# Scaling the blocks of a weight on GpSimd in place of VectorE

### Which function is being tuned?

```python
def nf4_quantize(w):
    blocks = w.reshape(-1).reshape(n_blocks, 64)
    scalers_1 = jnp.max(jnp.abs(blocks), axis=1)
    ...
    scaled = (blocks / scalers_1[:, None]).reshape(-1)
    idx = jnp.argmin(jnp.abs(scaled[:, None] - NF4), axis=-1)
    ...
w1, w2, w3 = nf4_roundtrip(weight1), nf4_roundtrip(weight2), nf4_roundtrip(weight3)
a = jnp.einsum('bsd,fd->bsf', x, w1)
b = jnp.einsum('bsd,fd->bsf', x, w2)
return jnp.einsum('bsf,df->bsd', jax.nn.silu(a) * b, w3)
```

### Which lines change?

The multiply by the inverse peaks moves from VectorE to GpSimd for all units but the first. All eleven are put into GpSimd's program behind its constants and ahead of its attention work. Each waits for the reciprocals of its part of the peaks, and VectorE waits for each before it clips the unit. Some names of semaphores that nothing uses are also dropped.

```diff
+    def peaks_for(u):
+
+        w, q = u // 4, u % 4
+        return min(n for n, part in enumerate(PEAKS) if part[0] == w and part[2] >= UB * (q + 1)) + 1
+
+    def scale(eng, u):
+        w, q = u // 4, u % 4
+        part = wn[w][:, UNIT * q:UNIT * (q + 1)].rearrange("p (n e) -> p n e", e=QB)
+        by = rpeak[:, w, UB * q:UB * (q + 1)].unsqueeze(2).broadcast_to([P, UB, QB])
+        return eng.tensor_tensor(part, part, by, ALU.mult)
...
         nc.gpsimd.memset(ones[:], 1.0).then_inc(const_b, 1)
+        for u in range(1, UNITS):
+            pool.wait_ge(inverted, peaks_for(u))
+            scale(nc.gpsimd, u).then_inc(scaled, 1)
...
             dve.wait_ge(peak_done, n + 1)
-            step(nc.vector.reciprocal(rpeak[:, w, lo:hi], peak[:, w, lo:hi]))
+            nc.vector.reciprocal(rpeak[:, w, lo:hi], peak[:, w, lo:hi]).then_inc(inverted, 1)
 
         def prepare(u):
             w, q = u // 4, u % 4
             part = wn[w][:, UNIT * q:UNIT * (q + 1)]
-            by = rpeak[:, w, UB * q:UB * (q + 1)].unsqueeze(2).broadcast_to([P, UB, QB])
-            step(nc.vector.tensor_tensor(part.rearrange("p (n e) -> p n e", e=QB),
-                                         part.rearrange("p (n e) -> p n e", e=QB), by, ALU.mult))
+            if u == 0:
+                dve.wait_ge(inverted, 1)
+                step(scale(nc.vector, 0))
+            else:
+
+                dve.wait_ge(scaled, u)
 
             nc.vector.tensor_scalar(part, part, -1.0, None, ALU.max).then_inc(clipped, 1)
```

More of the change, by code:

```diff
@@ L184, in weights_block @@
     edge_set = sem("edge_set")
+    inverted = sem("inverted")
+    scaled = sem("scaled")
     diag_set = sem("diag_set")
@@ L602, in head_attention_block @@
                  + [splits[:, SK * D * i:SK * D * (i + 1)] for i in range(3)] + [vst[:].rearrange("p k d -> p (k d)")])
-        names = ("w_in const_ln x_in cx_read xr_in xr_read out_done out_store ln_stat ln_var ln_rstd ln_done "
-                 "mrow_in mrow_read mall_in mcol_pe mcol_set msrc_set q_pe q_act q_mul q_pool q_store v_pe v_dve vt_ready a_pe max_done "
+        names = ("w_in const_ln x_in xr_in out_done out_store ln_stat ln_var ln_rstd ln_done "
+                 "mrow_in mrow_read mall_in mcol_pe mcol_set msrc_set q_pe q_act q_pool v_pe v_dve vt_ready a_pe max_done "
                  "nm_a nmp_done nm_pe nm_act b_pe exp_done av_pe av_act t_pe t_a t_done o_pe dch plch vt_zero vcopy "
```

### What did one profiled run look like?

One profiled execution on the slowest core, in us unless ns is written; L12 is line 12 of the kernel. 1 busy time (PEld: TensorE's weight loads), 2 busy tenths in 40 slices (PEclk: granted clock), 3 DMA queues, 4 the chain that ended last, 5 costly groups with the idle time before them and its releaser, 6 DMA issues.

```text
span 1463.1 us, 22978 instructions
## 1 busy us (share of the span) xinstructions
PE 1333.5 (91%) x8985; PEld 764.0 (52%) x9014; DVE 999.3 (68%) x1517; ACT 649.9 (44%) x941; POOL 224.8 (15%) x424
## 2 busy tenths in 40 slices
PE   5798878898988889987999999999999999999998
PEld 2344422222222223222767767776777777777776
DVE  8989578778787887785586856743457545475353
ACT  4677447777777777785263111122111321112210
POOL 2013133434334243321000000000000000000000
PEclk9999979999999999996999999999999999999999
DMA  6302212332334232231743311000020000111000
GB/s 191 114 18 63 74 50 70 116 97 76 104 93 132 84 102 70 88 105 58 257 154 119 105 63 58 2 30 1 23 66 1 30 1 1 53 35 30 2 1 30
DMA packets 78037, 101.21 MB, mean 69 GB/s; under 512 B 14679, under 2 KB 51647, under 8 KB 77927
## 3 DMA queue, kind: packets, MB, share of 16 engines
q1 hardware_dynamic: 75879, 99.43, 21.6%
q0 software_dynamic: 2048, 0.27, 0.1%
HBM read 78.07 MB, written 21.34 MB: 68 GB/s over the span
## 4 chain that ended last, share of the span: by engine, by line
PE 40%; DVE 8%; DMA 1%; issue 1%; ACT 1%; POOL 1%; POOLq 0%; DVEq 0%; SPq 0%; ACTq 0%
PE double L1743 13%; PE double L1757 11%; PE double L1769 6%; PE double L1822 3%; PE double L1790 3%; PE double L1779 3%; PE double L1809 1%; PE double L1727 1%; DVE stats L1930 1%; DMA x_early<-scr_x 1%; DVE hid L1977 1%; DVE gate L1975 1%; DVE x_early L1946 1%; DMA out_x<-x_early 1%; POOL rstd L1916 1%
## 5 line engine op out<-in xcount | busy, mean ns | idle before, releaser
L1019 ACT ACTIVATE prob<-level,head_scale 128x512 f32<-128x512 f32 x512 | 319.6, 681 | 94.4 <-PE level L935 92.9
L1333 DVE TENSOR_REDUCE nmx<-level 128x2 f32<-128x1024 f32 x256 | 305.2, 1220 | 77.9 <-PE level L925 77.9
L1855 ACT ACTIVATE th<-double 128x512 f32<-128x512 f32 x96 | 53.9, 561 | 384.4 <-PE double L1743 222.7
L935 PE MATMUL level<-stacks 59*128 59x512 f16 x512 | 176.3, 392 | 25.2 <-ACT prob L1019 25.2
L925 PE MATMUL level<-stacks 57*128 57x512 f16 x512 | 149.9, 396 | 11.3 <-DVE nmx L1333 10.6
L1743 PE MATMUL double<-x_parts,f0w 128*128 128x256 f16 x1408 | 156.6, 274 | 1.6 <-PEq L519 1.6
L1743 PE MATMUL double<-x_parts,f1w 128*128 128x256 f16 x1408 | 155.2, 273 | 0.0
L372 PE MATMUL level<-prob,x_parts 128*128 128x448 bf16 (+1 forms) x527 | 121.1, 383 | 31.8 <-ACT prob L324 17.2
L935 PEld LDWEIGHTS level<-stacks 59*128 59x128 f16 x512 | 40.5, 93 | 209.6 <-ACT prob L1019 166.7
L1743 PEld LDWEIGHTS double<-x_parts,f0w 128*128 128x128 bf16 x1408 | 138.4, 98 | 20.4 <-issue 2.3
L1743 PEld LDWEIGHTS double<-x_parts,f1w 128*128 128x128 bf16 x1408 | 137.5, 98 | 18.1 <-issue 0.3
(11 more groups left out here) (235 smaller groups left out, 1824.6 us busy)
## 6 DMA issues: line engine op xcount, KB each, us to landing
stacks<-scr_q SPq DMA_DIRECT2D x64, 96.0 KB
stacks<-scr_k SPq DMA_DIRECT2D x64, 96.0 KB
hid<-in_f1w1t SPq DMA_DIRECT2D x8, 704.0 KB, 6.3
hid<-in_f1w2t SPq DMA_DIRECT2D x8, 704.0 KB, 4.3
inputs<-in_x SPq DMA_DIRECT2D x8, 512.0 KB, 7.3
scr_q<-splits SPq DMA_DIRECT2D x16, 256.0 KB, 2.4
scr_k<-splits SPq DMA_DIRECT2D x16, 256.0 KB, 2.1
xres<-in_x SPq DMA_DIRECT2D x8, 512.0 KB, 6.6
```

The source lines that it names most:

```text
L935: nc.tensor.matmul(pB[n % 2], Ks[rows, g, j // 2, P * c:P * (c + 1)], Qs[rows, g, j // 2, :], start=True, stop=True).then_inc(s["b_pe"], 1)
L1019: nc.scalar.activation(prob[:, c, j, :], pB[(64 * b + 16 * g + 4 * c + j) % 2], ACT.Exp, scale=hscale[:, 5:6]).then_inc(s["exp_done"], 1)
L1333: nc.vector.tensor_reduce(nmx[:, g % 2, :, half, tt], pA[(32 * b + 8 * g + u // 2) % 2], AX.X, ALU.max, negate=True).then_inc(s["max_done" ...
L1855: y = nc.scalar.activation(th[:, 0:m, :], src[:, 0:m, 0:S], ACT.Tanh, scale=0.5 / XS)
```

### How fast was the old version?

| what | value |
|---|---|
| median of 3 runs | 1461.63 us (1460.28 to 1463.44) |
| profiled execution | 1464.9 us, span 1463.1 us |
| TensorE busy | 1333.5 us (91%) |
| VectorE busy | 999.3 us (68%) |
| ScalarE busy | 649.9 us (44%) |
| GpSimd busy | 224.8 us (15%) |
| mean granted TensorE clock | 0.974 |

### What did the forecast say?

VectorE was taken to bound the first 80 us of the weights stage, TensorE from about 80 us on. Terms 17 + 2 + 3 - 6.5 gave about 15.5 us longer: 1477 us, range 1463 to 1493 us.

### Did it help?

New time over old: 1.0086, so slower.

With the change the kernel takes 1474.83 us (median of 4 runs, 1471.90 to 1476.51) against 1461.92 us before (median of 4, 1460.28 to 1463.44): 12.9 us longer, a ratio of 1.0086 with a 95% interval of 1.0067 to 1.0106. The profiled execution after took 1471.9 us, span 1470.1 us; it is the shortest of its four, so a comparison of the two traces shows less of the loss than the medians do. The kernel before was run again beside the experiments, at 1463.1 us (median of twelve executions; a thirteenth, at 7278 us, is left out), and their ratios are to these runs.

A forecast was written before the change was run, and what follows sets the result against it.

The forecast's parts named there:

- VectorE loses 0.65 us for each GpSimd us under comparisons: Weights stage: about 26 of GpSimd's estimated 39 us of multiplies fall under VectorE's comparisons, which costs 17 us.
- Unit 1's wait: Start of the weights stage: unit 1 waits for its scaling on GpSimd, 3.6 against 1.62 us, costing 2 us.
- The displaced mask rows: GpSimd's mask-row preparation, about 5 us, now stands behind the scaling and collides with VectorE too, costing 3 us.
- The multiplies of units 2 to 5 save 6.5 us: Only these fall where VectorE is the limit, saving about 6.5 us; from about 80 us TensorE sets the pace.
- The rival: GpSimd's multiplies fit under VectorE's reductions and evictions, comparisons stay near 4.64 us: about 1454 us; faster by over 0.2%: 0.08.

### Why was the prediction right, and where its terms were off?

The kernel became 12.9 us slower; 15.5 us had been forecast, at 1477 us for 1474.8 measured. The main cause is the one named ahead: VectorE's comparisons and clips in SBUF do not run while GpSimd's multiplies do, and the multiplies were put where VectorE sets the pace. That the size came so near is in part luck: GpSimd's multiplies were shorter than forecast and each of their microseconds dearer, and some of the loss was given back later, which had been ruled out. When GpSimd made the eleven multiplies of a tile that nobody read, while VectorE still made its own, the kernel took 1481.2 us, 18 us more than before. When GpSimd's multiplies were cut to one block of 22, with all waits in place, it took 1454.6 us, some 20 us less than the change; that run compared other data, and its trace has 17.0 us of the difference by the end of the weights stage.

How the holding looks in the trace after the change, in VectorE's and then GpSimd's timeline of a narrow stretch:

```profile
52.67 2.75 DVE L438 TENSOR_SCALAR prob<-f1w 128x1408 bf16<-128x1408 bf16 x1
```

```profile
55.00 2.82 POOL L228 TENSOR_TENSOR f1w<-f1w,block_peak_inv 128x1408 bf16<-128x1408 bf16 x1
```

and in the busy time of the comparisons' line alone in three stretches:

```profile
core 0: us, DVE busy (x), PEclk, DMA share, GB/s
53.00:54.90 1.90, 1.90 (x1) 0.54 0.64 116
55.60:57.50 1.90, 1.90 (x1) 0.50 0.00 0
58.00:61.50 3.50, 3.50 (x9) 0.72 0.00 0
```

One comparison takes 2.75 us: it begins at 52.67 us, 0.45 us into a GpSimd multiply that lasts from 52.22 to 55.05 us, and ends at 55.42 us, about 0.4 us after it. The next comparison stands through the next multiply (55.00 to 57.82 us), which shows 2.82 us where the first of the four showed 2.55. Once GpSimd is done, the end of that comparison and the eight others are seen in 3.5 us. VectorE gets one comparison in for each multiply. The Trainium skill, "SBUF — State Buffer", section "Who interferes with whom", has the rule: VectorE and GpSimd share a pair of ports under an exclusive lock, and where a VectorE instruction runs in a mode that uses both its port pairs, as a tensor_scalar can, whichever issues first holds the lock for its whole instruction and the other fully blocks. The trace agrees, with 2.75 us for a comparison that alone takes about 0.46 (4.64 for ten). The same section says that a reduction on VectorE does not contend, and here one kept its 3.03 us under a GpSimd multiply.

Point by point:

- *VectorE loses 0.65 us for each GpSimd us under comparisons, 26 of 39 us, so 17 us in all.* The direction held and the two factors were off in opposite ways. GpSimd needs 2.68 us for a multiply, not the 3.6 scaled up from 512 columns of float32, so there were 29.2 us of multiplies and not 39. But a multiply takes more from VectorE than the smaller operations of the attention stage did: GpSimd made four of its multiplies in a row from 47.21 to 57.83 us, and the ten comparisons that ran into the last 5.16 us of them lost 4.4 us, 0.85 for each. In all the multiplies held VectorE up by some 14 us (its operations up to the first attention statistics took 19.2 us more than the same ones before, some 5 us of it under the displaced mask rows and constants).
- *Unit 1's wait costs 2 us.* The multiply on GpSimd came 2.66 us after VectorE was ready for it, in place of VectorE's own 1.62 us: 1.0 us net. VectorE's clip was then held by the next multiply for another 2.3 us.
- *The displaced mask rows cost 3 us.* With the mask rows and constants back ahead of the multiplies the kernel took 1470.7 us, 4.2 us less than the change. The displacement also has a gain: VectorE's fifteen diagonal weights took 3.43 us under GpSimd's constants before and 1.87 us after, and the peaks of units 1 to 3 were ready 1.15 us earlier. The forecast had no term for it.
- *The multiplies of units 2 to 5 save 6.5 us; from about 80 us on TensorE sets the pace, so what is lost early does not come back and what is saved late is worth little.* The four multiplies are saved, but after 80 us some of the loss does come back. VectorE is 15.1 us late at its first statistics and 13.4 at the clip of unit 5 (84.38 us, 70.95 before), whose multiply is the last of the four. It is 12.7 us late at the eviction that begins at 105.80 us after the change (93.06 before), and 9.6 three units later. TensorE is not the only limit there: GpSimd's attention work slows VectorE in that stretch (ten comparisons, with no wait for TensorE between them, took 9.24 us at 109.27 us before the change and 9.68 us at 120.06 us after it), and the lateness falls by 1.5 and 1.7 us from unit to unit, about the 1.6 us of a multiply. The last units cost some of it again, and 11.1 us are left at the end of the stage, 2.3 us less than at the clip of unit 5. This is the step that failed: a stage full of TensorE work from 80 to 100 us was taken as TensorE-bound to its end.
- *The rival: the multiplies fit under VectorE's reductions and evictions, and the kernel takes 1454 us.* Reductions and evictions do run free of GpSimd, but there are too few of them ahead of the comparisons: of the four multiplies from 47.21 to 57.83 us, about half fell on them, and the rest on a clip and comparisons. The time named for it, 1454 us, is about what the kernel takes when the multiplies are short.

The Trainium skill, "Perfetto Trace Analysis", section "Optimizing Scalar/DVE Operations", warns that moving work between VectorE and GpSimd might not help, since they share a port; here it cost 12.9 us.

### What carries over to other kernels?

GpSimd is not a free second VectorE: before moving an elementwise operation there, look in the trace for a stretch where VectorE's SBUF-to-SBUF operations ran beside GpSimd, and price each GpSimd microsecond at what they lost in it, here 0.85 us in the longest collision. At that price, moving 1.6 us off VectorE to buy 2.7 us on GpSimd under comparisons is a loss even with no wait between them (an estimate: 2.7 times 0.85 is 2.3 us). VectorE's reductions and evictions from PSUM kept their time beside GpSimd here, so moved work has room under them; no run here put it there alone. Look also at what the new work pushes back in the queue: the mask rows and constants, which had made VectorE 1.15 us late in the first 13 us, held it up for some 5 us when they ran from 70 us on.

### What did the runs show that was not expected?

- A very small operation can be held until the GpSimd multiply ends, like a large one: an 88x2 operation of 0.17 us that began at 34.04 us took 1.88 us, and GpSimd's run of two multiplies ended at 35.90 us. A small reduction and a reciprocal just ahead of it, under the same multiply, kept their 0.28 and 0.16 us.
- GpSimd is held too. In the run in which VectorE still made its own multiplies, a GpSimd multiply that needs 2.55 us took 3.93 us when VectorE was already in one, an operation with two SBUF inputs, so the two engines' timelines both show longer operations, and neither shows a wait.
- GpSimd's multiply of bf16 with a broadcast float32 factor is quicker for each column (2.68 us for 1408, 1.9 ns each) than its float32 operations (1.30 us for 512, 2.5 ns each).
